# Moving one-off work on VectorE away from the reciprocals of a gated cross-attention and mixture-of-experts kernel

**Profiler page.** One profiled execution on the slowest core, in us unless ns is written; L12 is line 12 of the kernel. 1 busy time (PEld: TensorE's weight loads), 2 busy tenths in 40 slices (PEclk: granted clock), 3 DMA queues, 4 the chain that ended last, 5 costly groups with the idle time before them and its releaser, 6 DMA issues.

```text
span 235.1 us, 4708 instructions
## 1 busy us (share of the span) xinstructions
PE 182.1 (77%) x1732; PEld 139.2 (59%) x1732; DVE 187.0 (80%) x419; ACT 110.9 (47%) x215; POOL 114.2 (49%) x124
## 2 busy tenths in 40 slices
PE   0696999869996899975999159956579999985900
PEld 0584765658565786655875049945477577763700
DVE  2677699987899977999479997796966467997991
ACT  3338955475543765437365350452353654544210
POOL 1067599004960049800920463465312367877871
PEclk9999999999999799999799758999976999999785
DMA  5998202600056000420020002034341611000001
GB/s 161 310 356 305 101 3 54 262 0 3 3 177 225 0 0 0 129 96 0 17 73 0 0 0 70 22 107 162 121 149 39 214 59 43 8 0 22 0 22 45
DMA packets 14224, 19.74 MB, mean 84 GB/s; under 512 B 1257, under 2 KB 11625, under 8 KB 14209
## 3 DMA queue, kind: packets, MB, share of 16 engines
q1 hardware_dynamic: 13312, 17.86, 22.7%
q0 software_dynamic: 608, 1.58, 2.0%
q10 hardware_dynamic: 288, 0.11, 0.2%
HBM read 11.16 MB, written 6.82 MB: 76 GB/s over the span
## 4 chain that ended last, share of the span: by engine, by line
DVE 48%; PE 28%; issue 8%; ACT 5%; DMA 5%; POOL 3%; SPq 0%; DVEq 0%; ACTq 0%; POOLq 0%
DVE at L1027 11%; PE bank L355 6%; DVE ews_lo L892 5%; PE bank L356 5%; PE bank L357 5%; PE bank L410 3%; DVE qf L1042 3%; PE bank L418 2%; PE bank L422 2%; DMA ctx_sb<-in_ctx_t 2%; DVE st L898 2%; DVE vv L1051 2%; DMA scratch_sh<-kf 2%; DVE at L1030 2%; DVE ctx_lo L892 1%
## 5 line engine op out<-in xcount | busy, mean ns | idle before, releaser
L1027 DVE RECIPROCAL at<-at 128x512 f32<-128x512 f32 x8 | 26.7, 3343 | 0.0
L1310 POOL TENSOR_TENSOR xnT_lo<-full,xnT_hi 128x512 fp32r<-128x512 f32 x10 | 12.7, 1287 | 14.6 <-ACT full L676 14.6
L703 ACT ACTIVATE ctx_hi<-at 128x512 fp32r<-128x512 f32 x8 | 5.0, 631 | 28.5 <-DVE at L1030 28.5
L1323 POOL TENSOR_SCALAR ctx_hi<-ctx_sb 128x1024 fp32r<-128x1024 f32 x3 | 3.2, 1055 | 31.5 <-PE bank L410 31.5
L1291 POOL TENSOR_TENSOR rs_cur<-ve,neg_half 128x4 f32<-128x4 f32 x8 | 9.7, 1212 | 14.9 <-issue 9.4
L355 PE MATMUL bank<-wo_hi,ctx_hi 128*128 128x256 f32 x32 | 10.7, 335 | 6.6 <-DVE ctx_lo L892 6.6
L1042 DVE TENSOR_SCALAR qf<-bank,cols_sb 128x512 f32<-128x512 f32 x16 | 11.3, 746 | 5.2 <-PE bank L410 5.2
L369 PE MATMUL bank<-ident_sb,xn 128*128 128x128 f32 x64 | 10.5, 316 | 6.1 <-ACT full L676 5.1
L725 ACT ACTIVATE qf<-bank,cols_sb 128x512 f32<-128x512 f32 x16 | 10.2, 692 | 9.6 <-PE bank L410 9.6
L434 PE MATMUL bank<-qf,kvd 128*32 128x512 f32 x128 | 14.6, 595 | 0.2 <-DVE kvd L1082 0.2
L355 PE MATMUL bank<-ews_hi,kT_hi 128*128 128x512 f32 x32 | 14.0, 438 | 0.6 <-DVE kf L1144 0.6
(11 more groups left out here) (237 smaller groups left out, 650.6 us busy)
## 6 DMA issues: line engine op xcount, KB each, us to landing
ew_st<-in_ew SPq DMA_DIRECT2D x4, 768.0 KB, 4.6
scratch_x<-xs SPq DMA_DIRECT2D x4, 512.0 KB, 4.3
scratch_sh<-kf SPq DMA_DIRECT2D x4, 512.0 KB, 3.0
out<-kf SPq DMA_DIRECT2D x4, 512.0 KB, 3.0
xs<-in_x SPq DMA_DIRECT2D x1, 1536.0 KB, 11.3
ctx_sb<-in_ctx_t SPq DMA_DIRECT2D x3, 512.0 KB, 4.8
x_cur<-xs SPq DMA_DIRECT2D x3, 512.0 KB, 4.0
ctx_sb<-in_ctx_t SPq DMA_DIRECT2D x2, 256.0 KB, 5.3
```

The source lines that it names most:

```text
L1027: dve.reciprocal(at[:, c, :], at[:, c, :]).then_inc(rden_ready, 1)
L1310: pool.tensor_tensor(pair[1][:, m, :], full[:, m, :], pair[0][:, m, :].bitcast(F32), ALU.subtract)\
```

**Starting point.**

| | before |
|---|---|
| median of 3 runs | 236.34 us (236.13 to 236.37) |
| profiled execution, its own time | 236.91 us |
| its span | 235.1 us |
| mean granted clock of PE | 0.926 of full speed |
| busy PE / DVE / ACT / POOL | 182.1 / 187.0 / 110.9 / 114.2 us |
| share of the chain that ended last: DVE / PE | 48% / 28% |

**Task.**

```python
def attention(query, key, value):             # 4 x 512 x 256
    qf = relu(q @ Wf + bf); kf = relu(k @ Wf + bf)          # per head, 64 features
    kv = einsum('bshf,bshd->bhfd', kf, v)
    out = einsum('bshf,bhfd->bshd', qf, kv)
    q_k_sum = einsum('bshf,bhf->bsh', qf, kf.sum(1))
    return (out / (q_k_sum[..., None] + EPS)).reshape(B, S, D) @ Wo + bo
x = x + tanh(g_xattn) * attention(layernorm(x), ctx, ctx)
y = layernorm(x)
sh = ln(silu(y @ sw1.T + sb1) * (y @ sw2.T + sb2)) @ sw3.T + sb3
x_moe = y[index_b, index_t]                   # 512 rows
h1 = einsum('md,ehd->meh', x_moe, ew1) + eb1; h2 = ...  # 8 experts
z = ln(silu(h1) * h2); out_all = einsum('meh,edh->med', z, ew3) + eb3
x = x + tanh(g_ffn) * sh.at[index_b, index_t].set(gate0 * sh_rows + gate1 * picked_expert)
```

**Patch.** The split of the expert weights goes from DVE to POOL, one pass later: POOL does slab b-1 at the end of its own `attention(b)`, and the last slab between two layer norms behind the passes. The transfer of the next slab still waits for that split. The index arithmetic is cut in three: two pieces go into DVE's pass 0, the rest to pass 1 ahead of the last query features. The bias parts are cut into first parts and rests and are spread over passes 1 to 3. The memsets of `rank_w` go to the start of DVE's program.

```diff
--- before.py
+++ after.py
@@ -921,14 +921,15 @@
                 dve.tensor_scalar(nm[:, T * b:T * b + T], mv1[:, T * b:T * b + T, 0], -1.0, None, ALU.mult)\
                    .then_inc(ve_ready, 1)
 
-            def bf16_parts(whole, dst, m1, m2, count):
-
-
-                for n, m in enumerate((m1, m2)):
-                    dve.tensor_copy(dst, whole).then_inc(parts, 1)
-                    dve.wait_ge(parts, count + 2 * n + 1)
-                    dve.scalar_tensor_tensor(whole, dst, m, whole, ALU.mult, ALU.add).then_inc(parts, 1)
-                    dve.wait_ge(parts, count + 2 * n + 2)
+            def bf16_part(whole, dst, m, count):
+
+
+                dve.tensor_copy(dst, whole).then_inc(parts, 1)
+                dve.wait_ge(parts, count + 1)
+                dve.scalar_tensor_tensor(whole, dst, m, whole, ALU.mult, ALU.add).then_inc(parts, 1)
+                dve.wait_ge(parts, count + 2)
+
+            def bf16_last_part(whole, dst):
                 dve.tensor_copy(dst, whole).then_inc(parts, 1)
 
             dve.sem_inc(yo_ready, 2)
@@ -937,6 +938,8 @@
             dve.memset(ones_sb[:], 1.0).then_inc(consts_ready, 1)
             dve.memset(kvd[:], 0.0).then_inc(kvd_zero, 1)
             dve.memset(att_eps[:], ATT_EPS).then_inc(bf_consts, 1)
+            for e in range(E):
+                dve.memset(rank_w[:, :, e], float(E - e)).then_inc(rank_ready, 1)
 
             step = [0]
 
@@ -964,14 +967,24 @@
             dve.tensor_copy(bf3[:].rearrange("p (h f) -> p h f", f=FD), bc(row_bf, 8)).then_inc(bf3_step, 1)
             weight_lo(2)
 
-            def shared_biases():
+            shared_row = row2(R_SB, 2 * H + D)
+
+            def shared_bias_first():
                 dve.tensor_copy(ident_bf[:], ident_sb[:]).then_inc(bf_consts, 1)
                 dve.tensor_copy(ones3[:], pm_sb[:, 0:1].to_broadcast([P, P])).then_inc(bf_consts, 1)
                 dve.wait_ge(in_moe, 64)
-                bf16_parts(row2(R_SB, 2 * H + D), bias3[:], pm_sb[:, 1:2], pm_sb[:, 2:3], 0)
-
-            def expert_biases():
-                bf16_parts(eb_st[:], eb3p[:], pm_sb[0:3 * E, 3:4], pm_sb[0:3 * E, 4:5], 5)
+                bf16_part(shared_row, bias3[:], pm_sb[:, 1:2], 0)
+
+            def shared_bias_rest():
+                bf16_part(shared_row, bias3[:], pm_sb[:, 2:3], 2)
+                bf16_last_part(shared_row, bias3[:])
+
+            def expert_bias_first():
+                bf16_part(eb_st[:], eb3p[:], pm_sb[0:3 * E, 3:4], 5)
+
+            def expert_bias_rest():
+                bf16_part(eb_st[:], eb3p[:], pm_sb[0:3 * E, 4:5], 7)
+                bf16_last_part(eb_st[:], eb3p[:])
 
             def bo_row():
                 dve.wait_ge(tanh_ready, 1)
@@ -999,18 +1012,20 @@
                 dve.tensor_scalar(nm[:, rows], mv2[:, :, 0], -1.0, None, ALU.mult).then_inc(ve_ready, 1)
                 dve.wait_ge(ve_ready, 2 * b + 2 * NB + 2)
 
+            def index_part(n):
+
+                size = (NB, S)[n]
+                dve.wait_ge(in_idx, 16)
+                v, neg = idf[:, n, :], idf[:, 2 + n, :]
+                link(idx_step, dve.tensor_copy(v, idx_i[:, n, :]))
+                link(idx_step, dve.tensor_scalar(neg, v, 0.0, float(size), ALU.is_lt, ALU.mult))
+                link(idx_step, dve.tensor_tensor(v, v, neg, ALU.add))
+                link(idx_step, dve.tensor_scalar(neg, v, 0.0, None, ALU.is_ge))
+                link(idx_step, dve.scalar_tensor_tensor(idf[:, 4 + n, :], v, float(size - 1), neg, ALU.is_le, ALU.mult))
+                link(idx_step, dve.tensor_scalar(v, v, 0.0, float(size - 1), ALU.max, ALU.min))
+
             def index_rows():
 
-
-                dve.wait_ge(in_idx, 16)
-                for n, size in ((0, NB), (1, S)):
-                    v, neg = idf[:, n, :], idf[:, 2 + n, :]
-                    link(idx_step, dve.tensor_copy(v, idx_i[:, n, :]))
-                    link(idx_step, dve.tensor_scalar(neg, v, 0.0, float(size), ALU.is_lt, ALU.mult))
-                    link(idx_step, dve.tensor_tensor(v, v, neg, ALU.add))
-                    link(idx_step, dve.tensor_scalar(neg, v, 0.0, None, ALU.is_ge))
-                    link(idx_step, dve.scalar_tensor_tensor(idf[:, 4 + n, :], v, float(size - 1), neg, ALU.is_le, ALU.mult))
-                    link(idx_step, dve.tensor_scalar(v, v, 0.0, float(size - 1), ALU.max, ALU.min))
                 link(idx_step, dve.scalar_tensor_tensor(idf[:, 6, :], idf[:, 0, :], float(S), idf[:, 1, :], ALU.mult, ALU.add))
                 link(idx_step, dve.tensor_copy(gidx[:], idf[:, 6, :]))
                 link(idx_step, dve.tensor_tensor(idf[:, 7, :], idf[:, 4, :], idf[:, 5, :], ALU.mult))
@@ -1018,9 +1033,6 @@
                 link(idx_step, dve.tensor_scalar(idf[:, 7, :], idf[:, 7, :], -float(N), float(N), ALU.mult, ALU.add))
                 link(idx_step, dve.tensor_tensor(idf[:, 6, :], idf[:, 6, :], idf[:, 7, :], ALU.add))
                 dve.tensor_copy(sidx[:], idf[:, 6, :]).then_inc(idx_ready, 1)
-
-                for e in range(E):
-                    dve.memset(rank_w[:, :, e], float(E - e)).then_inc(rank_ready, 1)
 
             def normalise(b, c):
                 dve.wait_ge(den_ready, 2 * b + c + 1)
@@ -1058,12 +1070,14 @@
                         low(xnT2[1][:, k, :], bank[6 + k][:], xnT2[0][:, k, :], xnT_ready)
                     for n in range(3, 6):
                         weight_lo(n)
+                    index_part(0)
                 else:
                     normalise(b - 1, 1)
                     output_lo(b - 1)
                 key_relu(b, 1, (2, 3))
                 if first:
                     bo_row()
+                    index_part(1)
                 else:
                     residual(b - 1, (bank[0], bank[1]))
                 query_relu(b, 0, (2, 3))
@@ -1072,6 +1086,10 @@
                     x_stats(2)
                 else:
                     x1_stats(b - 1)
+                if b == 1:
+                    index_rows()
+                elif b == 3:
+                    expert_bias_first()
                 query_relu(b, 1, (2, 3))
                 if first:
                     dve.wait_ge(kvd_zero, 1)
@@ -1081,17 +1099,14 @@
                 for a in range(2):
                     dve.tensor_copy(dst[64 * a:64 * a + 64, :, HD * a:HD * a + HD],
                                     src[64 * a:64 * a + 64, :, HD * a:HD * a + HD]).then_inc(kvd_ready, 1)
-                for n in range(ECB):
-                    dve.wait_ge(ew_hi, b * ECB + n + 1)
-                    low(ew2[1][:, b * ECB + n, :], ew_st[:, n, :], ew2[0][:, b * ECB + n, :], ew_lo)
                 if b == 0:
                     x_stats(3)
                 elif b == 1:
-                    index_rows()
+                    shared_bias_first()
                 elif b == 2:
-                    shared_biases()
+                    shared_bias_rest()
                 else:
-                    expert_biases()
+                    expert_bias_rest()
 
             for b in range(NB):
                 attention(b, b == 0)
@@ -1310,6 +1325,14 @@
                 pool.tensor_tensor(pair[1][:, m, :], full[:, m, :], pair[0][:, m, :].bitcast(F32), ALU.subtract)\
                     .then_inc(done, 1)
 
+            def expert_lo(b):
+
+                pool.wait_ge(ew_hi, ECB * b + ECB)
+                pool.sem_inc(pool_held, 1)
+                for n in range(ECB):
+                    pool.tensor_tensor(ew2[1][:, b * ECB + n, :], ew_st[:, n, :], ew2[0][:, b * ECB + n, :].bitcast(F32),
+                                       ALU.subtract).then_inc(ew_lo, 1)
+
             def attention(b, first):
                 if first:
                     pool.wait_ge(consts_ready, 2)
@@ -1334,6 +1357,7 @@
                 if not first:
                     norm_prepare(b + 1)
                     norm_rows(b + 1, x_cur)
+                    expert_lo(b - 1)
 
             attention(0, True)
             with pool.Fori(1, NB) as b:
@@ -1360,9 +1384,11 @@
                 norm_rows(n, x1[:, (n - NB) * T:(n - NB) * T + T, :])
 
             rows_low(NB)
-            for n in (NB + 1, NB + 2):
-                norm_prepare(n)
-                norm_x1(n)
+            norm_prepare(NB + 1)
+            norm_x1(NB + 1)
+            expert_lo(NB - 1)
+            norm_prepare(NB + 2)
+            norm_x1(NB + 2)
             rows_low(NB + 1)
             rows_low(NB + 2)
             rs3_pow(0)
```

**Predicted.** DVE was taken to bound the kernel between passes, and PE after the change. Savings of 9.5 us in the passes and 3 behind the last, less 0.6 in pass 0, made 11.9, giving 224.4 us, range 221 to 229.

**Outcome.** The edit cost 0.81% of the run time.

The change made the kernel slightly slower, by about 2 us. The ratio of the times is 1.0081 (95% interval 1.0053 to 1.0108), and the median went from 237.25 to 238.31 us. Some executions, eight of the twenty before the change and none after it, took longer at a lower granted clock; medians include them and ratios leave them out. The profiled execution took 239.30 us, with a span of 237.5.

What follows compares the result with a forecast made beforehand.

Steps and rivals of the forecast that it cites:

- Work ahead of the reciprocals bounds each pass; with it gone PE does: Between passes: reciprocals start 3 to 5 us earlier, PE loses 10.0 us of waits in three passes; 9.5 counted as saved.
- Pass 0 pays about 0.6 us for index pieces: In pass 0, index pieces now standing ahead of the query features cost about 0.6 us.
- Behind the last pass 3 us: After the last pass the reciprocal comes about 2.5 us behind the kvd copy instead of 5.5, saving 3 us.
- POOL has room for the splits: The expert splits take POOL about 3.9 us a pass, inside its 17.1 us of idle time.
- That rival: Late slab and context loads stall ACT's expert copies and POOL's context split, some 4 us times three: 237.5 us; slower 0.04.

**Why the prediction was wrong.**

The prediction was 224.4 us, a gain of about 12; the change cost about 2 us (ratio 1.0081). Main cause: three of the pieces that the change moves on VectorE (DVE), two of index arithmetic and one of bias parts, were put at 0.6 us in pass 0 and at nothing in the other passes. At their new places they ran beside long GpSimd (POOL) instructions and took 15.6 us instead of about 3.5. Moving just these three pieces once more, with everything else of the change kept, brought 238.31 us down to 222.88.

A second place changes both what POOL runs beside a piece and what stands behind it in DVE's program. Two runs keep the pieces at their place and change what POOL runs there: with POOL's instructions cut to a quarter or a half the kernel took 225.93 us, and with the expert split back on DVE the bias part took 1.2 us at the place where it took 3.1. So it is POOL's instruction that makes a piece long. That the piece then delays the pass by as much comes from its place, ahead of the features and the copy (of the key and value sums into `kvd`) that TensorE (PE) waits for.

Step by step:

- **"Work ahead of the reciprocals bounds each pass; with it gone PE does": right.** With the pieces out of POOL's way the time from one kvd copy to the next was 25.2, 25.9 and 26.1 us instead of 28.4, 29.8 and 30.9, and PE was busy for 75.8 of 77.3 us. The prediction had 25.4 us of PE work in a pass. The saving, 11.8 us in three passes, was even more than the 9.5 counted. In the changed kernel itself only the pass in which no piece was moved ahead of a feature came near it (26.2 instead of 29.8).
- **"Pass 0 pays about 0.6 us for index pieces": this term failed.** The second piece took 7.2 us (1.2 where POOL is idle), and pass 0 grew by 4.7 us (12.9 instead of 8.1 from the `bo` row, a small operation ahead of that piece, to the kvd copy). The first piece took 1.4 us and cost nothing that shows: behind it DVE waited 2.1 us for PE, in the kernel before 1.9.
- **Two terms were missing.** The last six index operations at the end of pass 1 took 5.3 us instead of 1.2 and kept the kvd copy from PE for 3.5 us. The first part of the expert biases in pass 3 took 3.1 us instead of 1.2, and PE waited 3.1 us for the kvd copy behind it. The prediction named neither; DVE had about 1 us of idle time at those places before, and only about that much work was to come there.
- **The lower clock made both dearer.** After 3.5 us without work PE's product with kvd took 5.32 us in pass 1 instead of 3.64; the granted clock read 0.52 of full speed in its first 2.4 us, the 1.2 GHz level. In pass 3 it took 5.10 us, at a granted clock of 0.71 over its length. With the index operations elsewhere, or the bias part elsewhere, that product took 3.64 again.
- **"Behind the last pass 3 us": about 0.6 came.** The reciprocal there did start 2.8 us behind the kvd copy instead of 5.5, close to the 2.5 counted, but the gain was lost behind it. The stretch from that copy to the last residual went from 21.3 to 20.6 us, and reached 19.4 with the bias piece moved. Two subtractions on DVE took 3.45 us beside POOL's instead of about 1.5, and the matmuls of the last product with Wo took 0.41 us to its end, where before the change the last of them took 0.28 (granted clock 0.54 of full speed from 138 to 147 us, and 0.64 from 136 to 145 before).
- **"POOL has room for the splits": right.** The split alone, with index and bias work left at its place, gave 229.07 us, 0.9690 of the time before (0.9585 to 0.9794). The feared lateness of slab and context loads did not come: from 30 to 150 us ACT waited for no load in the changed kernel. That rival's 237.5 us (its own sum, 224.4 and three times 4, is 236.4) lies near the measured 238.31 by chance.

The 222.88 us with the pieces moved is near the forecast of 224.4, but partly by luck: the passes gave more than counted, the stretch behind them less.

Why a piece of four elements a partition can take 7 us: in the changed kernel four of its operations lasted 2.37, 0.97, 2.20 and 1.19 us and ended within 0.05 us of the end of the POOL instruction beside them. With POOL's instructions cut to 0.7 us each, the same operations at the same place took 0.65 to 0.72 us, one beside a 1.04 us instruction 0.98, and the kernel 225.93 us. Each operation of the chain depends on the one before, and in the trace POOL has started its next instruction by the time the next operation comes, so that one waits again. Whether operations that don't depend on each other would share one wait was not tried.

The Trainium skill, "SBUF — State Buffer", section "Who interferes with whom", states that VectorE and GpSimd share a pair of SBUF ports as an exclusive lock held for a whole instruction. It says that copies, casts and scalar operations contend for it when they run in a mode that uses both ports, and operations with two SBUF inputs when the GpSimd instruction reads SBUF. By that rule a short operation waits for the end of the running GpSimd instruction; the trace agrees for POOL's large tiles (2.37 us beside a POOL instruction of 2.37). It does not for POOL's 128x4 power, recorded with 1.01 us: three index operations beside it took 0.16 to 0.17 us each, and there the measurement decides. The page also says that an operation with at most one SBUF input, outside those modes, does not contend; the query features read their tensor from PSUM, and two of them took 1.41 us in the changed kernel beside POOL's subtractions, as in the kernel before beside its addition.

The sign stood in the trace of the kernel before: one 128x4 operation of pass 0, the variance at 30.45 us, took 1.70 us there and 0.17 the other three times. It lay in the stretch into which a chain of six such operations was to be moved. The expert split on DVE itself was another: three subtractions took 4.22 us in pass 0, beside POOL, and 1.90 in pass 3, where POOL stood idle.

```profile
30.45 1.70 DVE L919 TENSOR_SCALAR ve<-mv 128x4 f32<-128x4 f32 x1
...
34.34 4.22 DVE L892 TENSOR_TENSOR ews_lo<-ew_st,ews_hi 128x512 fp32r<-128x512 f32 x3
...
123.43 1.90 DVE L892 TENSOR_TENSOR ews_lo<-ew_st,ews_hi 128x512 fp32r<-128x512 f32 x3
```

What stays open: the two halves of the change do not add up. The split's move alone gained about 7 us, and the moved pieces alone (with the split left on DVE) about 1 (235.09 us, 0.9947 of the time before, where 239 to 246 had been expected); both together lost 2. Part of it is in the rows: with the split on DVE, POOL did less at the later pass ends, so the bias part was short and DVE's splits behind the first two kvd copies took 1.9 and 2.1 us instead of 4.2 and 3.3. How the rest arises was not varied. The start up to the bo row moved by 3 us between executions, and its cause was not looked for.

**What to carry to other kernels.**

A small DVE operation does not have its duration with it when it is moved: look what POOL runs at the new place, and count for each link of a dependent chain one of POOL's instructions on large tiles. Put such chains where POOL is idle, or cut POOL's instructions; here the first was worth 15 us and the second 12, and both together (222.87 us) no more than the first alone (223.18). Read each part of a bundled change alone: here the split was a gain of about 7 us, and the moved pieces took it back.

**What the runs showed that was not expected.**

- Forms differ. On DVE, beside POOL's expert split, the reciprocal took 3.35 us as always, and four BN_STATS beside POOL's additions 1.40 as always; the 128x512 product behind a reciprocal took 1.54 us instead of 0.69, and the two last subtractions of the output split 3.45 instead of about 1.5.
- Not every POOL instruction holds DVE up: with only the split moved, five index operations took 0.17 us each beside POOL's 128x4 power of 1.02 us.
- POOL paid little: its splits took 3.8 to 4.2 us for three, about the 3.9 that was counted.
- Busier is not slower: with POOL's instructions cut, POOL was busy for 134.7 us instead of 128.5, and the kernel was 12 us faster.
